# A convolution tap moved behind the attention product of the third query group

## The chip, the core and the metric

The kernel runs on one core of a Trainium2 chip. The metric is the device time of one execution in microseconds (us), the median of several runs. In the rows, PE is TensorE's matmuls and PEld its weight loads, DVE is VectorE, ACT ScalarE, POOL GpSimd and SP the queue that issues most transfers.

## The reference, cut to what matters

```
B, H, W, C, NH = 8, 32, 32, 768, 12                  # f32; heads of 64 channels
q, k, v = gn(x) @ wq.T + bq, (gn(x) @ wk.T + bk) / 8, gn(x) @ wv.T + bv
lepe = depthwise_conv_5x5(v, lepe_w) + lepe_b        # 25 taps for each channel
attn = softmax(rotate(q) @ rotate(k).T + mask)       # 1024 x 1024 for each head
y    = x + (attn @ v + lepe) @ wo.T + bo
```

## The kernel before, in words

The work goes image by image (8), and within an image in six **steps** of 128 channels, which are two heads. The six are called, by the code's `kind`: first, plain, plain, norm, split, last. In norm and split the next image's normalised input is made beside the rest (`apply` on GpSimd, `high` on ScalarE, `low` on VectorE), so these two steps carry more. After the last step of an image comes the output projection (L823), in which TensorE is the busy engine.

A step treats 16 score tiles (2 heads by 8 blocks of 128 queries), one for each slot `i`. For tile `i`, TensorE makes the scores in PSUM (L758), VectorE adds the mask, negates and takes the minimum (L937, the "masked minimum"), ScalarE makes the exponentials and their row sums (L653), TensorE transposes these two slots later (L766), and ScalarE copies the transposes to SBUF (`turned_out`, L618). Four tiles make a **group**. For each of the four groups of a step:

- TensorE multiplies the group's probabilities with the values (`values(g)`, L778), and spreads the inverse row sums over the same shape by eight small products (L786), for which VectorE gives the inverses (`inverse(g)`, L910).
- ScalarE copies the spread inverses to SBUF (`inverse_out(g)`, L625).
- VectorE multiplies the two (`attended(g)`, L914). Its semaphore `s_att` tells TensorE that the PSUM accumulator `pv` is free: `values(g+1)` waits for it, and for the last transposes' copy.

What the text calls the **third product** is `attended(2)`, L914 in slot 17. `values(3)` waits for it, one block of 32 matmuls near the end of a step.

Beside this TensorE projects the next step's keys, queries and values (L719) in units of 18 matmuls; before a unit, ScalarE must have copied the last unit out of the one bank `pj` (L583).

The 5x5 convolution has 25 taps. ScalarE makes 14 of them as scaled copies of the padded image (L634) into two buffers, and GpSimd sums these in SBUF (L563, "adds", numbered 2 to 13 here by the tap that they take). VectorE makes the other 11 in SBUF itself, each a multiply-add into `dw` (L903; the first is L900) that waits for the one before. GpSimd's last add of a step, "add 14", takes `dw` and waits for all 11. The table in `taps({slot: count})` sets in which slot VectorE makes its taps. In first, plain, norm and split they stand: tap 8 in slot 15, taps 9 and 10 in slot 16, tap 11 in slot 17. In last tap 8 stands in slot 14, and the others the same.

Behind the taps of slot 17 VectorE's program holds, in order: in first and plain four statistics instructions of the next image's input (L147), in norm and split two `low` (L224); then `attended(3)`, the copy of half the turned values (`value_out`, L872), the copy of the next step's tap weights (L928, SBUF to SBUF), and the next step's first masked minimum. In last it is `attended(3)`, a sum over the whole tile (`output_sum`, L921, which waits for add 14) and `output_low` (L925).

All five programs are written out in order by hand, with semaphores between them; nothing reorders them.

Of the kernel before, what the change touches and what calls it, by code (L numbers as in the profile page):

```python
# [326 lines left out]
def main(nc, shared, xt, mask, gavg_in, out, w_scr):  # L327
# [4 lines left out]
    with ExitStack() as ctx:  # L332
# [512 lines left out]
        def _(dve):  # L845
# [10 lines left out]
            def rotate_cos(p, n):  # L856
                dve.wait_ge(s_swap[n], p * 32 + 32)
                nc.vector.tensor_tensor(kq[:, n, :], kq[:, n, :], cos_sb[:], ALU.mult).then_inc(s_rcos, 1)

            def rotate_sum(p, n):  # L860
                dve.wait_ge(s_rcos, p * 2 + (n + 1))
                dve.wait_ge(s_rsin, p * 2 + (n + 1))
                nc.vector.tensor_tensor(kq[:, n, :], kq[:, n, :], kq_swap[:, n, :], ALU.add).then_inc(s_rot, 1)  # L863

            def rotated_low(p, n):
                dve.wait_ge(s_rhi, p * 2 + (n + 1))
                nc.vector.tensor_tensor(kq_lo[:, n, :], kq[:, n, :], kq_hi[:, n, :], ALU.subtract).then_inc(s_rlo, 1)

            def value_out(p):
                dve.wait_ge(s_vt, p * 2 + 2)  # L870
                dve.wait_ge(s_pv, p * NG + FREE)
                nc.vector.tensor_copy(v_nat[:, 4:8], ps[:, 1, 1, :].rearrange("p (k h c) -> p k h c", k=4, h=2)  # L872
                                      ).then_inc(s_vev, 1)
# [7 lines left out]
            def step(t, b, j, jn, kind, par):  # L881
                first, last = kind == "first", kind == "last"
                done = [0]

                image = dw[:].rearrange("p (r c) -> p r c", c=SIDE)

                def taps(n):

                    for _ in range(n):
                        k = done[0]  # L890
                        if k >= DVE_TAPS:
                            return
                        w = POOL_TAPS + k
                        r, c = w // KS, w % KS
                        src = v_pad[:, r:r + SIDE, c:c + SIDE]
                        if k == 0:
                            dve.wait_ge(s_vpad, t + 1)
                            dve.wait_ge(s_cols, t + 1)
                            dve.wait_ge(s_add, t * POOL_TAPS + FREE)
                            ins = nc.vector.tensor_scalar(image, src, dw_cols[:, w:w + 1], None, ALU.mult)  # L900
                        else:
                            dve.wait_ge(s_dw, t * DVE_TAPS + k)
                            ins = nc.vector.scalar_tensor_tensor(image, src, dw_cols[:, w:w + 1], image,  # L903
                                                                 ALU.mult, ALU.add)
                        ins.then_inc(s_dw, 1)
                        done[0] += 1

                def inverse(g):
                    dve.wait_ge(s_exp, t * NQ + NG * (g + 1) + FREE)
                    nc.vector.reciprocal(rowrec[:, NG * g:NG * g + NG], rowsum[:, NG * g:NG * g + NG]).then_inc(s_rec, 1)  # L910

                def attended(g):
                    dve.wait_ge(s_inv, t * NG + (g + 1))
                    nc.vector.tensor_tensor(attended_of(j)[:, g * GQ:(g + 1) * GQ], pv[:, 0, :],  # L914
                                            attended_of(j)[:, g * GQ:(g + 1) * GQ], ALU.mult).then_inc(s_att, 1)

                def output_sum(p, k):

                    dve.wait_ge(s_att, p * NG + NG + FREE)
                    dve.wait_ge(s_add, (p + 1) * POOL_TAPS + FREE)  # L920
                    nc.vector.tensor_tensor(dw_all[:], attended_of(k), dw_all[:], ALU.add).then_inc(s_ota, 1)  # L921

                def output_low(p, k):
                    dve.wait_ge(s_othi, p + 1 + FREE)
                    nc.vector.tensor_tensor(o_split[:, k, 1, :], dw_all[:], o_split[:, k, 0, :],  # L925
                                            ALU.subtract).then_inc(s_otlo, 1)

                nc.vector.tensor_copy(dw_cols[:], cols[:, j, :]).then_inc(s_cols, 1)  # L928
                for i in range(NQ + 5):
                    if i >= LAG + 3 and (i - LAG - 3) % NG == 0 and i < NQ + 2:  # L930
                        inverse((i - LAG - 3) // NG)
                    if i < NQ:
                        dve.wait_ge(s_s, t * NQ + (i + 1))
                        dve.wait_ge(s_exp, t * NQ + max(i - 1, 0) + FREE)
                        dve.wait_ge(s_mask[i % NMASK], t * 16 * (NQ // NMASK) + 16 * (i // NMASK + 1))
                        dve.sem_inc(s_gate, 1)
                        nc.vector.tensor_tensor_reduce(out=ps[:, i % 2].rearrange("p a n -> p (a n)"),  # L937
                                                       in0=ps[:, i % 2].rearrange("p a n -> p (a n)"),
                                                       in1=mask_sb[:, i % NMASK, :], scale=-1.0, scalar=BIG, op0=ALU.add,
                                                       op1=ALU.min, accum_out=neg_max[:, i:i + 1]).then_inc(s_min, 1)  # L940
                    if i in INVERSE_AT:
                        attended(INVERSE_AT[i])
                    if kind == "norm":
                        if i == 0:
                            shared.aggregate(dve, b + 1)
                        if i == 3:
                            shared.deviations(dve, b + 1)
                        if i == 5:
                            shared.scale_shift(dve, b + 1)
                    if i == 1 and not first:  # L950
                        output_sum(t - 1, j - 1)
                    if last:
                        taps({2: 1, 3: 1, 4: 1, 5: 1, 6: 1, 9: 1, 11: 1, 14: 1, 16: 2, 17: 1}.get(i, 0))
                    else:
                        taps({2: 1, 3: 1, 4: 1, 5: 1, 6: 1, 9: 1, 13: 1, 15: 1, 16: 2, 17: 1}.get(i, 0))
                    if first and i == 17:
                        dve.wait_ge(shared.small, (b + 1) * shared.SMALL + FREE)
                        for n in range(2):
                            dve.wait_ge(shared.x_in[n], (b + 1) * 16 + 16)
                        shared.stats(dve, 0, 1 - par)  # L960
                    if first and i == 18:
                        shared.stats(dve, NT - 1, 1 - par)
                    if kind == "" and i in (17, 18):
                        shared.stats(dve, j * 2 + (i - 18), 1 - par)
                    for c in LOW_AT.get((kind, i), ()):
                        shared.low(dve, b + 1, c, 1 - par)
                    turn = 5 if last else 4
                    for n in range(2):
                        if i == 7 + turn * n:
                            rotate_cos(t + 1, n)  # L970
                        if i == 8 + turn * n:
                            rotate_sum(t + 1, n)
                        if i == 10 + turn * n:
                            rotated_low(t + 1, n)
                if last:
                    output_sum(t, j)
                    output_low(t, j)
                dve.wait_ge(s_dw, t * DVE_TAPS + DVE_TAPS)
                value_out(t + 1)

            def after(b):
                for a in range(2 * NT):
# [4 lines left out]
                                            ALU.add).then_inc(s_res, 1)  # L987

            steps(dve, step, after)


# [35 lines left out]
```

## Time and profile before

| | |
|---|---|
| median of 3 runs | 4006.2 us (4005.69 to 4007.36) |
| profiled execution, its own time | 4007.02 us |
| its span in the trace | 4005.2 us |
| PE busy | 3837.4 us, 96% |
| DVE busy | 3121.1 us, 78% |
| ACT busy | 2950.1 us, 74% |
| POOL busy | 2320.7 us, 58% |
| mean granted TensorE clock | 0.994 |

Busy shares are means over the whole span. Transfers and the start-up take part in the first 100 us or so; behind that the kernel is 8 images of alike steps, so a change in a step counts 8 times for each step kind (16 for plain). In a timeline row the second number is the duration and the last bracket the engine's idle time before the row, with what ended it.

### The profile page before, as it was taken

To read this page: it belongs to the slowest core of one execution; us is meant where nothing else is said; L and a number is where in the kernel's file an instruction comes from. 1 tells how busy PE (TensorE), PEld (TensorE's weight loads), DVE (VectorE), ACT (ScalarE), POOL (GpSimd) and SP (SyncE) were. 2 spreads that over 40 slices of the span, in tenths; PEclk is the share of its full clock that TensorE was granted. 3 is DMA by queue.
4 is the path that set the end of the run, shared out by engine and by line. 5 is a ranking of instruction groups with operands and counts; after the bars stand their busy time and mean duration, and the time that the engine had idled before them with its cause. 6 is when DMAs were issued, how large, how long until landed. Compare 5 with 4: busy or idle time off the path is not lost.

```text
span 4005.2 us, 74026 instructions
## 1 busy us (share of the span) xinstructions
PE 3837.4 (96%) x24560; PEld 2230.3 (56%) x24560; DVE 3121.1 (78%) x3300; ACT 2950.1 (74%) x3943; POOL 2320.7 (58%) x868
## 2 busy tenths in 40 slices
PE   3999999999999999999999999999999999999999
PEld 1555555555555555555545555556555565555555
DVE  4798858989489894988849888588965889669885
ACT  3787858878487884878748887578866887678884
POOL 1566636667266672657726576366754666456663
PEclk9999999999999999999999999999999999999999
DMA  7655545555555455555555554555545555465554
GB/s 279 208 170 164 169 151 205 172 169 167 167 185 171 163 175 175 173 178 168 160 183 163 179 167 144 202 178 175 162 144 197 174 173 158 148 213 172 170 164 134
DMA packets 222360, 698.10 MB, mean 174 GB/s; under 512 B 30400, under 2 KB 30656, under 8 KB 217792
## 3 DMA queue, kind: packets, MB, share of 16 engines
q1 hardware_dynamic: 208192, 668.67, 51.3%
q10 hardware_dynamic: 13824, 25.17, 1.6%
q8 instruction: 175, 2.87, 0.3%
q14 instruction: 169, 1.38, 0.1%
HBM read 530.67 MB, written 34.60 MB: 141 GB/s over the span
## 4 chain that ended last, share of the span: by engine, by line
PE 76%; issue 9%; DVE 6%; ACT 4%; DMA 1%; SPq 1%; POOL 0%; DVEq 0%; ACTq 0%; POOLq 0%
PE pj L719 24%; PE pv L778 15%; PE ps L758 14%; PE pt L766 13%; PE ps L823 8%; DVE dw L903 3%; DVE ps L937 2%; PE pv L786 2%; ACT prob L653 1%; ACT p_turned L618 1%; PE ps L731 1%; ACT tap L634 1%; PE pv L169 1%; DMA out_t<-out_sb 1%; ACT kq L583 0%
## 5 line engine op out<-in xcount | busy, mean ns | idle before, releaser
L563 POOL TENSOR_TENSOR dw_all<-dw_all,tap 128x1024 f32<-128x1024 f32 x576 | 1588.6, 2758 | 692.7 <-ACT tap L634 675.4
L719 PE MATMUL pj<-x,w_sb 128*128 128x512 f16 x5292 | 1281.7, 381 | 54.7 <-DMA w_sb<-w_scr 40.7
L937 DVE CUSTOM_DVE_ANT_0 ps<-ps,mask_sb 128x1024 f32<-128x1024 f32 x768 | 940.6, 1225 | 414.0 <-PE ps L758 268.7
L903 DVE SCALAR_TENSOR_TENSOR dw<-v_pad,dw_cols,dw 128x1024 f32<-128x1024 f32 x480 | 1060.1, 2208 | 3.1
L653 ACT ACTIVATE prob<-ps,neg_max 128x1024 f32<-128x1024 f32 x768 | 856.5, 1115 | 212.0 <-DVE neg_max L937 204.6
L618 ACT ACTIVATE p_turned<-pt 128x1024 f32<-128x1024 f32 x768 | 786.9, 1025 | 218.8 <-PE pt L766 216.4
L778 PE MATMUL pv<-p_turned,v_nat 128*64 128x256 f32 x6144 | 783.8, 393 | 64.1 <-DVE o_split L914 50.2
L719 PEld LDWEIGHTS pj<-x,w_sb 128*128 128x128 f16 x5292 | 487.1, 98 | 636.9 <-issue 150.8
L766 PEld LDWEIGHTS pt<-ident,prob 128*128 128x128 f32 x6144 | 712.7, 141 | 174.3 <-issue 52.6
L766 PE MATMUL pt<-ident,prob 128*128 128x128 f32 x6144 | 801.3, 273 | 6.2 <-ACT p_turned L618 5.9
L634 ACT ACTIVATE tap<-v_pad,dw_cols 128x1024 f32<-128x1024 f32 x672 | 788.4, 1173 | 2.0 <-POOL dw_all L563 2.0
L778 PEld LDWEIGHTS pv<-p_turned,v_nat 128*64 128x64 f32 x6144 | 407.3, 138 | 318.5 <-DVE o_split L914 88.9
L758 PE MATMUL ps<-k_hihi,q_stack 128*128 128x512 f16 x1536 | 458.0, 380 | 18.3 <-ACT prob L653 8.6
L758 PE MATMUL ps<-k_lolo,q_stack 128*128 128x512 f16 x1536 | 457.9, 380 | 0.0
L563 POOL TENSOR_TENSOR dw_all<-tap 128x1024 f32<-128x1024 f32 x48 | 133.4, 2780 | 441.0 <-ACT tap L634 435.3
L823 PE MATMUL ps<-o_split,wo_sb 128*128 128x512 f16 x1728 | 375.6, 379 | 0.0
L542 POOL TENSOR_TENSOR o_split<-dw_all,o_split 128x1024 f16<-128x1024 f32 (+1 forms) x40 | 90.2, 2255 | 397.7 <-ACT o_split L641 397.7
L528 POOL TENSOR_TENSOR kq_swap<-kq_swap,sin_sb 128x1024 f32<-128x1024 f32 x98 | 288.6, 2945 | 48.0 <-DMA kq_swap<-kq 48.0
L863 DVE TENSOR_TENSOR kq<-kq,kq_swap 128x1024 f32<-128x1024 f32 x98 | 254.5, 2597 | 43.0 <-POOL kq_swap L528 43.0
L823 PEld LDWEIGHTS ps<-o_split,wo_sb 128*128 128x128 f16 x1728 | 169.1, 98 | 202.1 <-DVE v_nat L872 0.3
L986 DVE TENSOR_TENSOR out_sb<-out_sb,x_res 128x512 f32<-128x512 f32 x96 | 65.7, 692 | 264.7 <-ACT out_sb L692 264.7
L758 PEld LDWEIGHTS ps<-k_hihi,q_stack 128*128 128x128 f16 x1536 | 145.7, 98 | 200.0 <-issue 24.3
(79 smaller groups left out, 2630.8 us busy)
## 6 DMA issues: line engine op xcount, KB each, us to landing
mask_sb<-mask_in SPq DMA_DIRECT2D x768, 512.0 KB, 3.5
kq_swap<-kq SPq DMA_DIRECT2D x196, 256.0 KB, 2.4
w_sb<-w_scr SPq DMA_DIRECT2D x50, 768.0 KB, 4.5
x<-xt_in SPq DMA_DIRECT2D x18, 1536.0 KB, 9.7
k_hihi<-kq_swap SPq DMA_DIRECT2D x196, 128.0 KB, 2.3
k_lolo<-kq_swap SPq DMA_DIRECT2D x196, 128.0 KB, 2.4
q_stack<-kq_swap SPq DMA_DIRECT2D x196, 128.0 KB, 2.3
x_res<-xt_in SPq DMA_DIRECT2D x96, 256.0 KB, 2.9
```

What stands on the lines that cost most here:

```text
L528: nc.gpsimd.tensor_tensor(kq_swap[:, n, :], kq_swap[:, n, :], sin_sb[:], ALU.mult).then_inc(s_rsin, 1)
L563: nc.gpsimd.tensor_tensor(dw_all[:], tap[:, 0] if k == 1 else dw_all[:], dw[:] if k == DW_AT else tap[:, n % 2], ALU.add).then_inc(s_add, 1)
L618: nc.scalar.activation(p_turned[:, i // NG % 2, i % 2, :, i // 2 % 2 * P:(i // 2 % 2 + 1) * P], pt[:].rearrange("p a (k q) -> p (a k) q", ...
L634: nc.scalar.activation(tap[:, k % 2].rearrange("p (r c) -> p r c", c=SIDE), v_pad[:, r:r + SIDE, c:c + SIDE], ACT.Identity, scale=dw_cols[ ...
L653: nc.scalar.activation(prob[:, i % NPROB, :], ps[:, i % 2].rearrange("p a n -> p (a n)"), ACT.Exp, scale=-1.0, bias=neg_max[:, i:i + 1], a ...
L719: mm = nc.tensor.matmul(pj[:], w_sb[:, n, k, s, :], g.xn[buf][:, k, m, h * HALF:(h + 1) * HALF], start=(y == 0), stop=(y == PER - 1))
L758: mm = nc.tensor.matmul(ps[:, i % 2, n, :], q_stack[:, h, q * P:(q + 1) * P], k_part[:, h, n * HALF:(n + 1) * HALF], start=(s == 0), stop= ...
L766: mm = nc.tensor.transpose(pt[:, k // 4, k % 4 * P:(k % 4 + 1) * P], prob[:, i % NPROB, k * P:(k + 1) * P], ident[:])
L778: nc.tensor.matmul(pv[h * HD:(h + 1) * HD, 0, :], v_nat[:, k, h, :], p_turned[:, g % 2, h, k, :], start=(k == 0), stop=(k == NK - 1))
L823: mm = nc.tensor.matmul(ps[:, m % 2, h, :], wo_sb[:, k, s, m * P:(m + 1) * P], o_split[:, k, r, h * HALF:(h + 1) * HALF], start=(k == 0 an ...
L903: ins = nc.vector.scalar_tensor_tensor(image, src, dw_cols[:, w:w + 1], image, ALU.mult, ALU.add)
L937: nc.vector.tensor_tensor_reduce(out=ps[:, i % 2].rearrange("p a n -> p (a n)"), in0=ps[:, i % 2].rearrange("p a n -> p (a n)"), in1=mask_ ...
```

## The change

In both tables of slots, one of the two taps of slot 16 is moved to slot 17. In slot 17 VectorE's program has the inverse of the fourth group and the third product ahead of the taps. So tap 10 now stands behind the third product instead of ahead of it. No instruction is added or removed, and the programs of the other four engines are the same row for row.

```diff
                     if last:
-                        taps({2: 1, 3: 1, 4: 1, 5: 1, 6: 1, 9: 1, 11: 1, 14: 1, 16: 2, 17: 1}.get(i, 0))
+                        taps({2: 1, 3: 1, 4: 1, 5: 1, 6: 1, 9: 1, 11: 1, 14: 1, 16: 1, 17: 2}.get(i, 0))
                     else:
-                        taps({2: 1, 3: 1, 4: 1, 5: 1, 6: 1, 9: 1, 13: 1, 15: 1, 16: 2, 17: 1}.get(i, 0))
+                        taps({2: 1, 3: 1, 4: 1, 5: 1, 6: 1, 9: 1, 13: 1, 15: 1, 16: 1, 17: 2}.get(i, 0))
```

VectorE's program at the end of a first step (norm and split read the same), with what each row waits for. The first tap shown is tap 9, the last tap 11:

```order
 L903 SCALAR_TENSOR_TENSOR dw<-v_pad,dw_cols,dw 128x1024 [waits s_dw]
-L902 REGISTER_ALU
-L903 SCALAR_TENSOR_TENSOR dw<-v_pad,dw_cols,dw 128x1024 [waits s_dw]
 L909 REGISTER_ALU
 L910 RECIPROCAL rowrec<-rowsum 128x4 [waits s_exp]
 L913 REGISTER_ALU
 L914 TENSOR_TENSOR o_split<-pv,o_split 128x256 [waits s_inv]
+L902 REGISTER_ALU
+L903 SCALAR_TENSOR_TENSOR dw<-v_pad,dw_cols,dw 128x1024 [waits s_dw]
 L902 REGISTER_ALU
 L903 SCALAR_TENSOR_TENSOR dw<-v_pad,dw_cols,dw 128x1024 [waits s_dw]
```

Tap 10 went from ahead of the inverse (L910) to behind the third product (L914), where it is followed at once by tap 11.

The same place in the plain step, whose program is a loop body; the piece with the third product alone:

```order
 L914 ISA [waits s_inv]
 L914 TENSOR_TENSOR o_split<-pv,o_split 128x256
+L902 REGISTER_ALU
+L903 SCALAR_TENSOR_TENSOR dw<-v_pad,dw_cols,dw 128x1024 [waits s_dw]
 L902 REGISTER_ALU
 L903 SCALAR_TENSOR_TENSOR dw<-v_pad,dw_cols,dw 128x1024 [waits s_dw]
```

Here too two taps now follow the product directly, where there was one.

## Rows read from the trace of the kernel before

**Rows 1.** All waits: engine, line, releaser: total us, times, longest.
```profile
PE pv L778 <- DVE o_split L914: 50.2, 18, 3.3
```
**Rows 2.** Timeline at the end of a norm step (image 1): start us, us, row.
```profile
871.65 0.38 ACT L625 ACTIVATE o_split<-pv 128x256 f32<-128x256 f32 x1
871.83 2.35 POOL L563 TENSOR_TENSOR dw_all<-dw_all,tap 128x1024 f32<-128x1024 f32 x1 [1.08 <-ACT tap L634]
875.30 1.28 DVE L903 SCALAR_TENSOR_TENSOR dw<-v_pad,dw_cols,dw 128x1024 f32<-128x1024 f32 x1
875.66 3.15 POOL L563 TENSOR_TENSOR dw_all<-dw_all,tap 128x1024 f32<-128x1024 f32 x1 [1.47 <-ACT tap L634]
876.59 0.39 DVE L914 TENSOR_TENSOR o_split<-pv,o_split 128x256 f32<-128x256 f32 x1
876.90 2.99 DVE L903 SCALAR_TENSOR_TENSOR dw<-v_pad,dw_cols,dw 128x1024 f32<-128x1024 f32 x1
877.04 5.36 PE L778 MATMUL pv<-p_turned,v_nat 128*64 128x256 f32 x32 [3.29 <-DVE o_split L914]
879.97 3.27 POOL L563 TENSOR_TENSOR dw_all<-dw_all,dw 128x1024 f32<-128x1024 f32 x1 [1.16 <-DVE dw L903]
880.95 3.37 DVE L224 TENSOR_TENSOR x<-out_sb,x 128x1024 f16<-128x1024 f32 x1
884.24 0.41 DVE L914 TENSOR_TENSOR o_split<-pv,o_split 128x256 f32<-128x256 f32 x1
885.33 1.22 DVE L937 CUSTOM_DVE_ANT_0 ps<-ps,mask_sb 128x1024 f32<-128x1024 f32 x1
```
**Rows 3.** Busy time by engine in one stretch there, with granted clock (PEclk).
```profile
877.00:880.40 3.40, 3.36 (x22) 2.08 (x24) 3.40 (x2) 0.47 (x1) 2.24 (x2) 0.68 0.72 288
```
**Rows 4.** Timeline at the end of a plain step, into the next.
```profile
727.31 1.28 DVE L903 SCALAR_TENSOR_TENSOR dw<-v_pad,dw_cols,dw 128x1024 f32<-128x1024 f32 x1
727.92 0.38 ACT L625 ACTIVATE o_split<-pv 128x256 f32 x1
728.11 2.71 POOL L563 TENSOR_TENSOR dw_all<-dw_all,tap 128x1024 f32<-128x1024 f32 x1 [5.58 <-ACT tap L634]
728.91 2.99 DVE L903 SCALAR_TENSOR_TENSOR dw<-v_pad,dw_cols,dw 128x1024 f32<-128x1024 f32 x1
729.36 3.67 PE L778 MATMUL pv<-p_turned,v_nat 128*64 128x256 f32 x32 [0.33 <-ACT p_turned L618]
730.96 3.16 POOL L563 TENSOR_TENSOR dw_all<-dw_all,tap 128x1024 f32<-128x1024 f32 x1
731.82 2.46 DVE L147 BATCH_NORM_STATS2 bn<-x  x4
734.20 0.40 DVE L914 TENSOR_TENSOR o_split<-pv,o_split 128x256 f32 x1
735.32 1.35 DVE L928 COPY dw_cols<-cols 128x30 f32 x1
736.58 1.22 DVE L937 CUSTOM_DVE_ANT_0 ps<-ps,mask_sb 128x1024 f32<-128x1024 f32 x1
742.03 1.25 PE L719 MATMUL pj<-x,w_sb 128*128 128x512 f16 x5 [0.19 <-ACT kq L583]
```
**Rows 5.** Timeline of the split step's end: taps 8 to 10, and an add.
```profile
943.48 8.03 DVE L903 SCALAR_TENSOR_TENSOR dw<-v_pad,dw_cols,dw 128x1024 f32<-128x1024 f32 x3
947.15 3.28 POOL L563 TENSOR_TENSOR dw_all<-dw_all,tap 128x1024 f32<-128x1024 f32 x1 [1.33 <-ACT tap L634]
```
**Rows 6.** Timeline of a first step's end: adds 12 and 13.
```profile
656.29 3.40 POOL L563 TENSOR_TENSOR dw_all<-dw_all,tap 128x1024 f32<-128x1024 f32 x1 [2.55 <-ACT tap L634]
660.16 2.84 POOL L563 TENSOR_TENSOR dw_all<-dw_all,tap 128x1024 f32<-128x1024 f32 x1 [0.47 <-ACT tap L634]
```
**Rows 7.** The last step's end: timeline row of VectorE, then a chain row.
```profile
1028.40 1.23 DVE L921 TENSOR_TENSOR dw_all<-o_split,dw_all 128x1024 f32<-128x1024 f32 x1 [2.10 <-POOL dw_all L563]
1029.42 6.47 PE ps L823 x30
```

## The prediction, on record before the changed kernel ran

> **What bounds the kernel now.** I read the page first: PE is busy 96% of the span, so only its waits and what stretches it can matter. The list of waits then has one large wait of PE inside the steps, that of the fourth group's block for the third product: 50.2 us in 18 pieces, 3.3 us the longest [rows 1]. The change is aimed at it: it puts the product one tap earlier. So I read the end of each kind of step in the timeline, for three questions: what ends PE's wait there, what the taps meet, and what the end of VectorE's chain sets in the next step.
>
> The waits of about 3 us stand in the norm and the split step (16 in an execution). In norm, PE waits 3.29 us until 877.04, and the third product ended at 876.98 [rows 2]. Behind the wait the block takes 5.36 us instead of 3.67, and the granted clock of that stretch is 0.68 [rows 2 to 4]: PE runs part of it at the lower of its two levels, 1.2 instead of 2.4 GHz, after having stood still. In the plain step (16 too) PE waits 0.33 us, and not for VectorE but for the copy of the last transposes [rows 4]. There an earlier product buys nothing.
>
> **What the taps meet.** A tap alone takes 1.28 us [rows 2, 4], an add alone 2.35 [rows 2]. Where they meet they exclude each other. In the plain step tap 10 ends at 728.59 and add 12, there since 728.11, ends at 730.82, which is 2.23 later. Tap 11, there since 728.91, ends at 731.90, 1.08 after the add. Add 13, there since 730.96, ends at 734.12, 2.22 after tap 11 [rows 4]. So an instruction that is blocked ends 1.08 (tap) or 2.22 (add) after the blocker. Who waits gets its turn at the next boundary, though the other engine's next instruction follows at once: in norm the add of 879.97 is held up by a first VectorE instruction (3.27 instead of 2.35), and the second, begun at 880.95, ends at 884.32, 1.08 after the add's end at 883.24 [rows 2].
>
> The Trainium skill ("SBUF — State Buffer", section "Who interferes with whom") has the rule: a VectorE instruction with two SBUF inputs and a GpSimd instruction that reads SBUF share a port pair, the first to issue holds it for its whole length, the other fully blocks, and issue order decides. It speaks against this change. By the rule's whole durations (1.28 and 2.35 behind a blocker) the sum for a plain step below would be 2.2 instead of 1.65 us, an estimate; I keep to the 1.08 and 2.22 of the rows.
>
> **The change, step kind by step kind.** Nothing is added or removed, so all depends on where tap 10 falls.
>
> *Plain, 16 times.* Now tap 10 runs 727.31 to 728.59, free, since add 12 comes only at 728.11. After the change tap 9 ends at 727.27, and the third product must wait for ScalarE's copy of the inverses, which ends at 728.30 [rows 4]. Until now three taps covered that wait. VectorE stands idle about 1 us. The product begins at 728.34, and tap 10 comes 0.31 behind its start, as in norm (876.59, 876.90) [rows 2], at 728.65. By then add 12 has been running since 728.11; it ends at 730.46 (2.35), and tap 10 at 731.54 (+1.08). Add 13 has waited since 730.96, so it goes next: 733.76 (+2.22). Tap 11 ends at 734.84 (+1.08) instead of 731.90: **2.94 us later**. This is the cost of two turns lost to adds.
>
> What is queued behind it: four statistics and the fourth product. They take 2.38 us from start to start (731.82 to 734.20) and begin 0.08 before tap 11's end [rows 4], so the product starts at 734.76 + 2.38 = 737.14 instead of 734.20. From the fourth product to the next step's first masked minimum VectorE needs 1.09 us if nothing blocks (884.24 to 885.33) [rows 2]: 738.23. Before, the minimum was at 736.58, since the weights' copy lost time to add 14 (1.35 us) [rows 4]; add 14 now begins when tap 11 is done, at about 734.9, and is over by 737.3. So of 2.94 us, 1.29 are absorbed there, and the minimum comes **1.65 us later**.
>
> Does PE feel it? The minimum is followed on ScalarE by two exponentials and the copy that frees `pj`, and PE's third unit in the next step waits for this copy, 0.19 us already now [rows 4]. PE has no slack at this point, so I take the whole 1.65. Nor does it win it back later in the step, where it is the engine that the others wait for. Bounds: 0, if slack that I don't see absorbs it, and 2.94, all of tap 11's delay. Sum: 16 x 1.65 = 26.4 us.
>
> *First, 8 times.* Add 12 comes at 656.29, again ahead of tap 10's new place; it ends at 658.64, tap 10 at 659.72. But add 13 is issued only at 660.16 [rows 6], so tap 11 goes first, to 661.04. Before, tap 11 ended 1.08 after add 12's end (656.29 + 3.40 = 659.69), at 660.77. Later by 0.27: 8 x 0.27 = 2.2 us.
>
> *Norm, 8 times.* Tap 9 ends at 875.26. The copy of the inverses is long there (872.03), so the product runs at once, 1.3 us earlier. Tap 10 would start at 875.59, add 12 at 875.66 [rows 2]. With the tap first: 876.87, add 879.09, tap 11 880.17 instead of 879.89, 0.28 later; with the add first 0.5 later. The product and the inverse used to run while the add held tap 11 up; now they stand in the open. VectorE's chain from tap 11 on has no gap here (876.90 to 885.33), so the next step's first minimum comes 0.28 later, not earlier. PE gains 1.3 us at its block, and the half clock too, but the next step's start hangs on VectorE. Where PE was late itself by its half clock, some of the 0.28 is hidden; I take 0.2: 8 x 0.2 = 1.6 us.
>
> *Split, 8 times.* Tap 10 is blocked by an add that ends at 950.43, and ends 1.08 later, at 951.51 [rows 5]. Behind the product it is still blocked by that add and ends at the same time; the chain does not move. PE's block starts some 2.5 us earlier, with nothing following from it. 0 us; bounds 0 and, if half of that reached the next step, -10 in all.
>
> *Last, 8 times.* Taps 10 and 11 are late as in plain, but what follows waits for add 14 (2.10 us idle before the sum), and PE has 6.47 us of output products that don't need it [rows 7]. 0 us.
>
> Sum: 26.4 + 2.2 + 1.6 = 30.2 us. Against the profiled execution's 4007.0 us this gives 4037.2. That execution is 0.8 above the median, so the forecast for the median is **4036 us**, 0.75% slower.
>
> **The rivals.**
>
> *Faster.* If PE's waits for the third product are real losses, their removal pays: 50.2 us in total, less about 2 us left in each of 8 norm steps and 0.3 in each of 8 split steps (18), gives 32; and where the block took 5.36 us it falls by 1.69, perhaps in half of the 16, 14 more. Time: 3961. It decides at the next step's first minimum: if this moves earlier with PE, the gain stays. Against it, VectorE has no gap from 876.90 to 885.33 and its work there isn't less. I give it 9 in 100.
>
> *No change.* The plain step's delay is absorbed, since the third unit of the next step has more slack than the 0.19 us suggest, or the product's copy comes earlier. 4007 to 4012. 11 in 100.
>
> *Tap 11 ahead of add 13.* If in the plain step VectorE keeps its turn, tap 11 ends at 732.82, add 13 at 735.04, and add 14 then holds the weights' copy until 737.5: the minimum is 0.9 late. 16 x 0.9 + 3.8 = 18 us, 4024. The norm step's add of 879.97 speaks against it. 10 in 100.
>
> *The low clock moves.* PE's wait in norm and split does not vanish but moves behind the block, to where the next step waits for VectorE. If PE falls to the lower level there, 1.69 us more stand in front of work that has no slack; over 16 steps between 0 and 27 us, I take half: 4049. Each stall in a plain step adds to it. 15 in 100. The Trainium skill ("TensorE: Matmul & The Clock Gate", section "HAM oscillation — how this bites in real kernels") says that a wait between bursts of matmuls can throw the clock back each time. By it the low level follows the wait to its new place, which gives this rival's time.
>
> **How the numbers follow.** The forecast itself has 55 in 100, with a range of its own of 4027 to 4044 (the plain term between 1.1 and 2.1 us). With the two slower rivals that makes 80 slower by over 0.2%, which is 8 us and about what a measurement of this kernel can tell from no change. No change has 11, faster 9. The range for 8 in 10 leaves out the faster rival and no change: 4018 to 4054.
>
> **What the next profile would show.** In plain steps: the third product about 0.2 us ahead of its old place against the adds' with an idle time for L625 in front; tap 10 at about 2.9 us and tap 11 at about 3.3 us instead of 1.28 and 2.99; the first minimum about 9.9 us behind the third product's start instead of 8.0; PE waiting 1 to 2 us for `v_nat` and for the copy of `pj` early in the next step. In norm and split: the block released 1.3 and 2.5 us earlier, no half clock behind it, and the next step's first minimum at its old distance from tap 11. The forecast is wrong if the first minimum of a step behind a plain step isn't late, or if PE's third unit there doesn't follow it.

## The result, and the profile after

The changed kernel takes 4036.4 us (median of 4 runs, 4035.8 to 4040.9) against 4006.8 us before (4 runs): a ratio of 1.0075, with a 95% interval of 1.0057 to 1.0092. It is slower by 29.6 us. The forecast was 4036. The profiled execution has a span of 4034.0 us, 28.8 more than before, so the trace can be read for the whole difference. One execution of a variant further down (the copy of the tap weights moved) took 12762 us, and no ratio or interval here uses it.

The page's first line does not show where it comes from. PE and ACT are as busy as before, DVE's busy time rose by 26.8 us and POOL's fell by 24.0. The time for which an instruction stands blocked counts as busy (a tap below has 2.76 us instead of 1.28), so these sums move with it and don't tell what it cost:

```profile
PE 3837.3 (95%) x24560; PEld 2222.9 (55%) x24560; DVE 3147.9 (78%) x3300; ACT 2956.7 (73%) x3943; POOL 2296.7 (57%) x868
```

The list of waits (who waited, for whom, total us, times, longest) shows that the wait the change aims at did shrink, from 50.2 us [rows 1] to 16.8. Others came in its place:

```profile
PE ps L758 <- DVE v_nat L872: 49.6, 32, 3.0
PE pj L719 <- ACT kq L583: 26.7, 39, 0.9
DVE o_split L914 <- ACT o_split L625: 26.5, 32, 1.1
PE pv L778 <- DVE o_split L914: 16.8, 11, 2.0
```

PE now waits for VectorE's half of the turned values at the start of the next step (49.6 us, 2.4 before), and more for the copy that frees `pj` (26.7, 13.2 before).

The end of a plain step in the changed kernel, the place of [rows 4] (start us, us, row, idle before and releaser; each tap is shown by itself):

```profile
733.85 0.38 ACT L625 ACTIVATE o_split<-pv 128x256 f32 x1
734.04 2.36 POOL L563 TENSOR_TENSOR dw_all<-dw_all,tap 128x1024 f32<-128x1024 f32 x1 [5.58 <-ACT tap L634]
734.38 0.42 DVE L914 TENSOR_TENSOR o_split<-pv,o_split 128x256 f32 x1 [1.10 <-ACT o_split L625]
734.72 2.76 DVE L903 SCALAR_TENSOR_TENSOR dw<-v_pad,dw_cols,dw 128x1024 f32<-128x1024 f32 x1
735.29 3.67 PE L778 MATMUL pv<-p_turned,v_nat 128*64 128x256 f32 x32 [0.33 <-ACT p_turned L618]
736.89 2.80 POOL L563 TENSOR_TENSOR dw_all<-dw_all,tap 128x1024 f32<-128x1024 f32 x1 [0.49 <-ACT tap L634]
737.51 3.26 DVE L903 SCALAR_TENSOR_TENSOR dw<-v_pad,dw_cols,dw 128x1024 f32<-128x1024 f32 x1
740.70 2.46 DVE L147 BATCH_NORM_STATS2 bn<-x  x4
743.07 0.41 DVE L914 TENSOR_TENSOR o_split<-pv,o_split 128x256 f32 x1
744.00 0.17 DVE L928 COPY dw_cols<-cols 128x30 f32 x1
744.08 1.23 DVE L937 CUSTOM_DVE_ANT_0 ps<-ps,mask_sb 128x1024 f32<-128x1024 f32 x1
744.14 0.60 PE L758 MATMUL ps<-k_hihi,q_stack 128*128 128x512 f16 x2 [0.90 <-DVE v_nat L872]
749.54 1.68 PE L719 MATMUL pj<-x,w_sb 128*128 128x512 f16 x7 [0.69 <-ACT kq L583]
```

Read it downward. The third product stands idle 1.10 us for ScalarE's copy. Add 12 began at 734.04, ahead of tap 10, which ends 1.08 us after it (737.48 after 736.40). Add 13 has waited since 736.89 and runs before tap 11: it ends at 739.69, 2.21 after tap 10. Tap 11 ends at 740.77, again 1.08 after the add. PE's block waits 0.33 us for the last transposes' copy, as before. The copy of the tap weights takes 0.17 us, where it stood blocked for add 14 before (1.35), which gives part of the delay back. The first masked minimum begins 9.70 us behind the product's start, where it was 7.98 (728.60 to 736.58). The taps take 2.76 and 3.26 us, within 0.01 us, in all 16 plain steps. PE then stands still 0.90 us before the second tile's scores and 0.69 us before its third unit.

### The profile page after: what moved, and what is told of

It is laid out like the page before. It is cut to its first block, busy times and chain, and to the rows that moved or that the text cites. A ratio compares the mean times of both kernels' runs of the same rounds, so it can differ in the third digit from the quotient of the medians.

```text
span 4034.0 us, 74026 instructions
## 1 busy us (share of the span) xinstructions
PE 3837.3 (95%) x24560; PEld 2222.9 (55%) x24560; DVE 3147.9 (78%) x3300; ACT 2956.7 (73%) x3943; POOL 2296.7 (57%) x868
## 4 chain that ended last, share of the span: by engine, by line
PE 68%; issue 15%; DVE 7%; ACT 6%; DMA 1%; POOL 1%; DVEq 1%; SPq 0%; ACTq 0%; POOLq 0%
PE pj L719 21%; PE pv L778 14%; PE ps L758 12%; PE pt L766 12%; PE ps L823 5%; DVE ps L937 2%; DVE dw L903 2%; PE pv L786 2%; ACT prob L653 1%; ACT tap L634 1%; ACT p_turned L618 1%; DVE bn L147 1%; PE ps L731 1%; ACT kq L583 1%; POOL dw_all L563 1%
## 5 line engine op out<-in xcount | busy, mean ns | idle before, releaser
L563 POOL TENSOR_TENSOR dw_all<-dw_all,tap 128x1024 f32<-128x1024 f32 x576 | 1564.9, 2717 | 712.2 <-ACT tap L634 697.4
L903 DVE SCALAR_TENSOR_TENSOR dw<-v_pad,dw_cols,dw 128x1024 f32<-128x1024 f32 x480 | 1100.5, 2293 | 3.1
L778 PE MATMUL pv<-p_turned,v_nat 128*64 128x256 f32 x6144 | 772.3, 388 | 33.5 <-DVE o_split L914 16.8
L634 ACT ACTIVATE tap<-v_pad,dw_cols 128x1024 f32<-128x1024 f32 x672 | 789.9, 1175 | 1.8 <-POOL dw_all L563 1.8
L758 PE MATMUL ps<-k_hihi,q_stack 128*128 128x512 f16 x1536 | 458.9, 380 | 62.8 <-DVE v_nat L872 49.6
L542 POOL TENSOR_TENSOR o_split<-dw_all,o_split 128x1024 f16<-128x1024 f32 (+1 forms) x40 | 89.9, 2248 | 412.3 <-ACT o_split L641 412.3
```

Of the source, the lines that this page charges most:

```text
L563: nc.gpsimd.tensor_tensor(dw_all[:], tap[:, 0] if k == 1 else dw_all[:], dw[:] if k == DW_AT else tap[:, n % 2], ALU.add).then_inc(s_add, 1)
L634: nc.scalar.activation(tap[:, k % 2].rearrange("p (r c) -> p r c", c=SIDE), v_pad[:, r:r + SIDE, c:c + SIDE], ACT.Identity, scale=dw_cols[ ...
L758: mm = nc.tensor.matmul(ps[:, i % 2, n, :], q_stack[:, h, q * P:(q + 1) * P], k_part[:, h, n * HALF:(n + 1) * HALF], start=(s == 0), stop= ...
L778: nc.tensor.matmul(pv[h * HD:(h + 1) * HD, 0, :], v_nat[:, k, h, :], p_turned[:, g % 2, h, k, :], start=(k == 0), stop=(k == NK - 1))
```

## The steps, measured one by one

From the traces: the time from the start of the slot 3 scores of a step to those of the next one, mean over the 8 images, by the kind of the first of the two steps (for last 7 times, across the output projection). Slot 3 lies right behind PE's third unit. The lower line is the part of norm's time from slot 3 to slot 15.

```
us                 first  plain 1  plain 2   norm   split   last
before             71.32   71.13    72.24   76.63   74.92  120.74
after              71.62   72.71    73.33   77.31   75.27  120.30
difference         +0.30   +1.58    +1.09   +0.68   +0.35   -0.44
only plain moved   71.34   72.69    73.32   77.14   74.88  120.60
norm, slots 3-15: before 48.99, after 49.49, only plain moved 49.47
```

Eight times the first five differences and seven times the last give 8 x 4.00 - 3.1 = 28.9 us; the two spans differ by 28.8. "Only plain moved" is the first experiment below.

The first plain step loses 1.58 us. The second loses 1.09 at once and 0.50 more inside the norm step, also where the tap was moved in plain steps alone; 1.59 together. The 0.50 is another case of one engine blocking the other. In norm's slot 3, a tiny VectorE instruction with two SBUF inputs (L180, 6 columns) meets GpSimd's L542, in all 8 norm steps. Before, and then after:

```profile
817.20 2.13 POOL L542 TENSOR_TENSOR o_split<-dw_all,o_split 128x1024 f16<-128x1024 f32 x1 [9.45 <-ACT o_split L641]
818.84 0.52 DVE L180 TENSOR_TENSOR nt<-dev 128x6 f32<-128x6 f32 x1
```

```profile
826.29 2.13 POOL L542 TENSOR_TENSOR o_split<-dw_all,o_split 128x1024 f16<-128x1024 f32 x1 [10.37 <-ACT o_split L641]
827.42 1.02 DVE L180 TENSOR_TENSOR nt<-dev 128x6 f32<-128x6 f32 x1
```

It ends 0.02 to 0.03 us after the GpSimd instruction in both, but now arrives 0.5 us earlier against it, so it stands blocked 0.50 us longer. What follows it on VectorE, and then PE's scores from slot 7 on, come 0.50 later. So what PE had in hand at that point is lost again.

## The experiments

**The tap moved in one group of step kinds at a time.** Three kernels, with this edit for the kinds named (`last` has its own table):

```diff
-  taps({2: 1, ..., 13: 1, 15: 1, 16: 2, 17: 1}.get(i, 0))
+  taps({2: 1, ..., 13: 1, 15: 1, 16: 1 if kind in MOVED else 2, 17: 2 if kind in MOVED else 1}.get(i, 0))
```

Plain alone. Expected:

> The tap is moved in the 16 plain steps alone. Lock theory (in plain steps tap 10 falls behind add 12 and tap 11 behind add 13, so the next step's first masked minimum is 1.6 us late and TensorE's third unit with it): 16 x 1.6 = 25 us slower than before, about 4032, nearly the whole loss of the change. Rival A (the loss sits in norm and split, where the low clock of TensorE moves into the next step): below 8 us slower. Rival B (the loss is spread over all steps, as 30 / 48 = 0.6 us each): 10 us slower.

Measured: 4031.5 against 4005.3 us, a ratio of 1.0068 (1.0053 to 1.0084), 26.2 us slower. The loss sits in the plain steps; rivals A and B fall.

Norm and split alone. Expected:

> The tap is moved in the 8 norm and 8 split steps alone, where TensorE waits 3 us for the third product. Lock theory, with VectorE's chain setting the next step's start: the waits shrink to 2.0 and 0.3 us and nothing is gained; 0 to 5 us slower than before, the latter if TensorE's low-clock stretch moves behind the wait's new place, early in the next step. Rival (the waits were real losses): 30 to 45 us faster. Rival A of the run before: 25 us slower.

Measured: 4006.4 against 4005.3 us, 1.0002 (0.9993 to 1.0011): no change that can be told. It lies inside the 0 to 5 us slower that were expected. PE's wait for the third product fell as in the change, and came back a step start later:

```profile
PE ps L758 <- DVE v_nat L872: 38.3, 16, 2.9
PE pv L778 <- ACT p_turned L618: 16.5, 40, 0.8
PE pv L778 <- DVE o_split L914: 16.1, 9, 2.0
```

Of 50.2 us, 34.1 vanished from before the block, and 38.3 stand before the second scores of 16 steps. The forecast's rival that these waits are real losses falls. By the measure of the table above this kernel's norm step is 0.17 us longer than before and its split step 0.48, 5.2 us in all; its first and last steps, which were not changed, are 0.20 and 0.36 shorter, and hide it.

First and last alone. Expected:

> The tap is moved in the 8 first and the 8 last steps alone. Lock theory: in first tap 11 gets its turn ahead of add 13, 0.3 us late, 2.4 us in all; in last both taps are late by turns as in plain, but output_sum waits for add 14 and TensorE has output products meanwhile: 0. Together 2 us slower, not to be told from no change. Rival B (every step loses about the same): 10 us slower.

Measured: 4009.1 against 4005.3 us, 1.0010 (1.0001 to 1.0019), 3.8 us, while the profiled execution's span is 4005.0, 0.2 less than before. The interval only just leaves out no change, and 2 us were expected. In this trace each first step is 0.30 us longer from slot 15 to the next slot 3 (23.14 to 23.44), 2.4 us in all. The three parts sum to 31.1 us, the whole change to 29.6.

**Are the adds the cause?** In both kernels, adds 12 and 13 on 8 of 1024 columns, which leaves part of two taps out of the sum:

```diff
+  w = 8 if k in (12, 13) else L
-  nc.gpsimd.tensor_tensor(dw_all[:], tap[:, 0] if k == 1 else dw_all[:], ...
+  nc.gpsimd.tensor_tensor(dw_all[:, :w], tap[:, 0, :w] if k == 1 else dw_all[:, :w], ...
```

Expected of the old order:

> The kernel before, with GpSimd's adds 12 and 13 of every step made on 8 of the 1024 columns (part of two taps is left out of the sum). It is the baseline of the next run. Lock theory: tap 11 no longer waits for add 12 (1.28 instead of 2.99 us), the next step's first minimum comes a little earlier or not at all, since in plain and first TensorE's turn of the values and the weights' copy bind it: 0 to 20 us faster than before.

and of the new one:

> The changed kernel with the same two adds made on 8 columns. Lock theory (the change costs because taps 10 and 11 each lose a turn to a whole add): with the adds gone the taps take 1.28 us each in either order and the change costs nothing: within 5 us of e4_before_small, both clearly faster than the changed kernel. Rival C (the change costs because VectorE now stands idle for ScalarE's copy of the inverses, 0.95 us in 16 plain steps, and drags the taps behind it): it stays about 15 us slower than e4_before_small. Rival D (the order itself costs, whatever the adds do): 25 to 30 us slower than e4_before_small.

Measured: 3943.1 us with the old order (4 runs, 3941.5 to 3944.7), 3943.8 with the new (3941.1 to 3944.2). Without whole adds the order costs 0.7 us, within the spread. The two plain steps take 70.76 and 72.24 us (slot 3 to slot 3) in both of these kernels, so the plain term is gone to the last hundredth. The plain step's end with the new order and small adds (line numbers are one higher here):

```profile
720.42 0.17 DVE L911 RECIPROCAL rowrec<-rowsum 128x4 f32<-128x4 f32 x1
721.69 0.42 DVE L915 TENSOR_TENSOR o_split<-pv,o_split 128x256 f32 x1 [1.09 <-ACT o_split L626]
722.03 2.60 DVE L904 SCALAR_TENSOR_TENSOR dw<-v_pad,dw_cols,dw 128x1024 f32<-128x1024 f32 x2
724.54 2.47 DVE L147 BATCH_NORM_STATS2 bn<-x  x4
727.38 0.42 DVE L915 TENSOR_TENSOR o_split<-pv,o_split 128x256 f32 x1 [0.37 <-ACT o_split L626]
```

The idle time for the copy of the inverses is there in full (1.09 us), but taps 10 and 11 take 2.60 us together instead of 6.05, and the fourth product waits for ScalarE, not for VectorE. So the idle time alone is covered (rival C falls), and the order costs only by its two lost turns (D falls). Both kernels are 62 us faster than the one before, more than the 20 us expected at most, and 93 us faster than the changed one. The 62 us are not spread over the steps: norm is 3.66 us shorter than before and split 3.37, which makes 56 us, while the plain steps are 0.37 and 0.00 shorter.

**Why norm and split gave nothing.** If VectorE's chain behind tap 11 keeps the gain, it must appear once that chain is shorter. The two `low` instructions of the norm step's end go behind the next step's first minima:

```diff
-LOW_AT = {("norm", 18): (0, 1), ("split", 2): (2,), ("split", 4): (3,), ("split", 18): (4, 5)}
+LOW_AT = {("split", 0): (0,), ("split", 1): (1,), ("split", 3): (2,), ("split", 5): (3,), ("split", 18): (4, 5)}
```

Without the tap's move. Expected:

> The kernel before with the two low instructions at the end of the norm step moved behind the first two masked minima of the split step, and the later two one slot on; the tap is not moved. If VectorE's chain at the norm step's end binds the next step's start, the first minimum comes 0.5 to 1 us earlier (then TensorE's block, still 3.3 us late, binds), 4 to 8 us faster; if the moved low instructions bind in slots 0 to 3 instead, nothing or a few us slower.

Measured: 4009.6 against 4005.3 us, 1.0012 (1.0003 to 1.0021), 4 us slower where 4 to 8 faster was expected. A miss. In norm, PE's block still starts after a wait of 3.3 us, and then runs at the low clock, in all 8 steps for a part of its length and in one of them for all of it. The first minimum comes 0.3 to 0.7 us earlier in the other seven, and the norm step is no shorter: 76.75 us on the mean, 76.63 before. This is the one step in which the whole block runs at the low clock:

```profile
1854.11 6.59 PE L778 MATMUL pv<-p_turned,v_nat 128*64 128x256 f32 x32 [3.27 <-DVE o_split L914]
1861.61 0.43 DVE L914 TENSOR_TENSOR o_split<-pv,o_split 128x256 f32<-128x256 f32 x1 [4.66 <-ACT o_split L625]
```

Here VectorE waits for PE (4.66 us), so what the block loses to its clock reaches the next step, which the two `low` had hidden. The stretch's granted clock (PEclk, behind the busy times) is 0.55:

```profile
1854.10:1860.70 6.60, 6.59 (x36) 3.75 (x38) 2.85 (x1) 0.47 (x1) 4.11 (x2) 0.55 0.20 81
```

The loss itself lies in the split step, which takes 75.94 us against 74.92, 8.2 us in all. The displaced `low` change what meets there: a VectorE instruction of slot 14 (L867) stands blocked in all 8 split steps (3.1 us, 2.2 in seven of eight before), the third product comes 0.6 us later in seven of them, and PE's block runs at the low clock in all 8 steps instead of 4, in 3 for its whole length. The block of image 4's split step before, and then with the `low` moved:

```profile
2415.59 3.67 PE L778 MATMUL pv<-p_turned,v_nat 128*64 128x256 f32 x32 [2.81 <-DVE o_split L914]
```

```profile
2420.60 6.66 PE L778 MATMUL pv<-p_turned,v_nat 128*64 128x256 f32 x32 [3.48 <-DVE o_split L914]
```

The same, with the tap moved in norm and split. Expected:

> The same, and the tap moved in norm and split. If VectorE's chain at the norm step's end was what kept the earlier third product from paying, it pays here: TensorE's block starts 1.3 us earlier in norm and the next minimum is no longer behind two low instructions, 8 x 1.3 = 10 us faster than v1_low_moved. If it doesn't pay, ScalarE or the displaced low instructions bind: within 4 us of v1_low_moved.

Measured: 3991.0 against 4005.3 us, 0.9968 (0.9956 to 0.9980): 14 us faster than before, and 18.6 us faster than without the tap's move. The same step end:

```profile
1846.24 3.67 PE L778 MATMUL pv<-p_turned,v_nat 128*64 128x256 f32 x32 [1.97 <-DVE o_split L914]
1850.81 0.42 DVE L914 TENSOR_TENSOR o_split<-pv,o_split 128x256 f32<-128x256 f32 x1
1853.09 1.22 DVE L937 CUSTOM_DVE_ANT_0 ps<-ps,mask_sb 128x1024 f32<-128x1024 f32 x1
```

From the block's start to the next step's first minimum it is 6.85 us here, where it was 8.29 (877.04 to 885.33) [rows 2]. In five of the eight norm steps the block still takes 5.36 us behind its wait of 2.0, and the stretch is 7.98. The norm step takes 74.80 us on the mean, 1.95 less than with the `low` moved alone, and this is 15.6 of the 18.6 us; the split step keeps most of its loss (75.74 us). So the move of this tap pays in norm when the chain behind it is short, and it was worth nothing while it was long.

**Fewer adds.** With the lock named, the split of the 25 taps is the next suspect: 13 on ScalarE and GpSimd instead of 14, and 12 on VectorE, the new one in slot 1.

```diff
-POOL_TAPS = 14
+POOL_TAPS = 13
-  taps({2: 1, 3: 1, ...
+  taps({1: 1, 2: 1, 3: 1, ...
```

On the kernel before. Expected:

> The kernel before with 13 instead of 14 taps on ScalarE and GpSimd, and 12 instead of 11 on VectorE, the new one in slot 1. If whole adds that lock VectorE out are what sets the ends of the steps, one add fewer (2.35 us of the shared turn against 1.28 for a tap, and in a slot where VectorE stands idle) makes it faster: 10 to 40 us. If VectorE's own work is the bound instead, 48 taps more cost up to 48 x 1.3 = 60 us.

Measured: 3969.3 against 4005.4 us, 0.9909 (0.9892 to 0.9925), 36 us faster. VectorE has 48 taps more, and the taps take less time together, 1027.5 us against 1060.1, since their mean fell from 2208 to 1946 ns. ScalarE makes 48 copies fewer as well (L634, 733.6 us instead of 788.4), and no run here takes that part of the gain from the rest:

```profile
L903 DVE SCALAR_TENSOR_TENSOR dw<-v_pad,dw_cols,dw 128x1024 f32<-128x1024 f32 x528 | 1027.5, 1946 | 3.1
```

On the kernel with the `low` and the tap moved. Expected:

> v2_low_moved_tap with the same 13 and 12 taps. If the two gains are of different places they add: 3991 less the gain of v5_13_adds over the kernel before; if they are of one stall, it stays near the better of the two.

Measured: 3965.2 us, 0.9896 (0.9880 to 0.9913). The two gains (36 and 14 us) don't add; together they give 40.

With the copy of the tap weights behind the step's first minimum instead of ahead of it, on the kernel with `low` and tap moved. Expected:

> v2_low_moved_tap with the copy of the tap weights moved behind a step's first masked minimum. In plain and first steps the copy waits for add 14 (1.35 us) ahead of that minimum; TensorE's third unit waits 0.19 us for what follows from it in a plain step. So the minimum comes about 1 us earlier, and 16 x 0.2 = 3 us are gained, not 16 x 1: TensorE is the bound right behind it.

Measured: 3989.3 us, 0.9956 (0.9940 to 0.9971), 1.7 us less than without the move, which can't be told from nothing; 3 us were expected. On top of all. Expected:

> v4_moved_13 with the copy of the tap weights moved as in v3_cols: 0 to 5 us faster than v4_moved_13.

Measured: 3958.8 against 4005.4 us (4 runs, 3957.1 to 3959.6), 0.9882 (0.9866 to 0.9899). It is the fastest version that makes the whole sum, 47 us faster than the kernel before and 78 faster than the changed one. It is 6.4 us faster than the one without this copy's move, where 0 to 5 were expected.

## Why the prediction was right, and where it was not

*The plain step* carried the forecast, and each of its steps stands in the trace: the product 1.10 us idle (about 1 was said), tap 10 behind add 12 (2.76 us instead of 1.28; 2.9 was said), add 13 ahead of tap 11 (3.26 us; 3.3 was said), the minimum 9.70 us behind the product (9.9). The term, 1.65 us each and 26.4 in all, measured 1.58 and 1.59, 25.4 in all; moved alone, 26.2 us. "PE has no slack at this point" held for the first plain step. Behind the second PE did have 0.5 us, ahead of norm's slot 3, and lost it again in slot 3 to a lock that the forecast did not look for. The claim that nothing is won back held only in the sum.

*First*: 0.27 said, 0.30 measured. Tap 11 did go ahead of add 13 (1.28 us). From slot 15 to the next slot 3, 0.30 us are lost in each of the eight steps (23.14 to 23.44). The stretch from slot 3 to 15 varies much more, from 47.6 to 49.0 us before and from 47.5 to 48.9 after, and it is luck that its means are the same.

*Norm*: 0.2 said. Of the 0.68 measured 0.50 belong to the plain step ahead, so 0.18. Tap 10 ran ahead of add 12, and tap 11 ended 0.30 us later (0.28 was said).

*Split*: forecast at nothing, measured 0.35 us, 2.8 in all. Here the rival "the low clock moves" came true in a small way. The block itself starts 2.5 us earlier and after 0.33 us of wait, but PE then stands still in front of the second scores, and the granted clock of the next stretch is 0.59. The timeline, and two of the stretches (after the busy times, PEclk):

```profile
958.69 3.67 PE L778 MATMUL pv<-p_turned,v_nat 128*64 128x256 f32 x32 [0.33 <-ACT p_turned L618]
969.49 0.60 PE L758 MATMUL ps<-k_hihi,q_stack 128*128 128x512 f16 x2 [2.86 <-DVE v_nat L872]
970.71 3.44 PE L719 MATMUL pj<-x,w_sb 128*128 128x512 f16 x9
```

```profile
966.00:969.40 3.40, 0.63 (x3) 0.10 (x1) 3.40 (x4) 0.00 (x0) 1.42 (x1) 1.00 0.00 0
969.40:972.80 3.40, 3.31 (x9) 1.22 (x10) 2.97 (x7) 1.70 (x3) 0.00 (x0) 0.59 0.27 73
```

Nine projections take 3.44 us instead of 2.11. This happened behind 5 of the 8 split steps and cost 0.3 to 0.5 us each, not the 1.69 of a whole low stretch, since ScalarE's copy was awaited anyway (in the three steps without the low clock PE waits 0.7 to 0.9 us for it). The eight waits are alike (2.85 to 3.04 us), and three of them brought no low clock. The split steps lost 2.8 us in all, where the rival took 13.5 for norm and split. The Trainium skill ("TensorE: Matmul & The Clock Gate", section "HAM oscillation — how this bites in real kernels") states that a wait between bursts brings the low clock back each time; the trace agrees for five of eight.

*Last*: forecast at nothing, measured 0.44 us shorter each. It lies in the three jumps back of the loop (one for every two images), from slot 15 of last to slot 3 of first: 78.36, 77.91 and 79.09 us before, 77.08, 77.13 and 77.18 after. Within a pair it is 73.9 to 74.7 in both. After the jump PE waits for the first exponentials; in the first and third jump of the kernel before the low clock follows. First jump, before (the wait, and the stretch with its granted clock), then after:

```profile
1085.68 0.60 PE L758 MATMUL ps<-k_hihi,q_stack 128*128 128x512 f16 x2 [3.15 <-ACT prob L653]
1085.80:1089.20 3.40, 3.40 (x14) 2.13 (x13) 1.90 (x3) 3.40 (x5) 0.00 (x0) 0.59 0.74 253
```

```profile
1094.83 0.61 PE L758 MATMUL ps<-k_hihi,q_stack 128*128 128x512 f16 x2 [2.52 <-ACT prob L653]
```

Why this wait is shorter after the change stays open. It is not the tap that was moved in last: the three jumps take 77.92, 78.97 and 77.92 us with first and last alone, and 77.07, 77.77 and 77.74 with norm and split alone. The term may be no more than what differs from one execution to the next: the kernel before took 4001.8 to 4007.7 us in 21 of them.

*The low clock in norm*: the forecast said that none follows the block. In 6 of 8 norm steps this holds. In two it is still there, behind a wait of 1.99 us:

```profile
2846.53 5.36 PE L778 MATMUL pv<-p_turned,v_nat 128*64 128x256 f32 x32 [1.99 <-DVE o_split L914]
```

So in the plain steps, which carry the forecast, the mechanism and its price were right. Two terms of opposite sign (+2.8 and -3.1 us) that were put at nothing cancel, and the four runs of the changed kernel lie up to 5 us apart. The agreement to 0.4 us is partly luck.

The rivals: *faster* falls with the norm-and-split experiment. *No change* falls with the plain one. *Tap 11 ahead of add 13* would have shown tap 11 at 1.28 us and add 13 late; it is the other way round. The lock rule of the Trainium skill ("SBUF — State Buffer", section "Who interferes with whom") agrees with the traces on who is blocked; by its whole durations the plain term would have been 2.2 us, an estimate; the runs show 1.6, since a blocked instruction ends 1.08 or 2.21 us after its blocker and not 1.28 or 2.35.

## What to carry to other kernels

Where two engines exclude each other, look for who holds the turn when an instruction arrives at its new place: one that fitted before a neighbour's instruction may cost two whole turns behind it, and the order's length says nothing of it. A long wait of the bounding engine is worth only what the next thing it waits for leaves: follow the chain of the engine that released it to the next step before counting the wait as gain. If the wait only moves, shorten that chain first; the same move then pays. Instructions that are moved to shorten it can meet the other engine where they now stand, as in the split step here.

## What the hardware showed beyond that

- Who waits gets its turn at the end of the other's instruction: a GpSimd add that waits runs between two VectorE taps that follow each other at once, in every plain step of the changed kernel (taps 2.76 and 3.26 us, 1.28 where nothing blocks).
- Even a VectorE instruction of 6 columns with two SBUF inputs waits until a GpSimd instruction on 1024 columns ends (1.02 us; 0.17 at 22.82 us, where none runs), and this delay reached the step's length (norm, 0.50 us).
- Two adds of 2.35 us shortened to 8 columns, in each of 48 steps, gave 62 us, though GpSimd is busy only 58% of the time and waits for ScalarE in most of the rest. Nearly all of it came in the norm and split steps (3.66 and 3.37 us each); PE's mean granted clock rose from 0.994 to 0.999.
